# New work tables, a gate-and-up-first tail, single output transfers and a reordered first GpSimd stage in a scan plus mixture-of-experts kernel

## The edit

Four things change. The output of a chunk, four transfers of 32 KB issued together, is now put in a list, and one transfer of the list is issued behind each later transpose; what is left goes at the end. In the part of the plan behind the last scan stage, down matmuls take the age 10.0 in place of about -11, so that gate and up matmuls that are ready go first. On GpSimd, `p_parts` is cut in two, and in the first stage its second half runs behind the low half of the tanh. The numbers that `plan()` uses are new, among them the list of weight pieces whose high half VectorE makes in place of ScalarE. `TH_ON_VECTOR` is 0, so that the branches that it guards are never taken.

```diff
--- before.py
+++ after.py
@@ -270,7 +270,7 @@
             def end_of(*item):
                 return done.get(item, FAR)
 
-            issued, pipe = [], [4.0]
+            issued, pipe, tail = [], [4.0], [False]
 
             def landing(j):
                 while len(issued) <= j:
@@ -309,7 +309,7 @@
                             ready = max(ready, end_of("finish", f - 1, 1))
                         if f == 0:
                             ready = max([ready] + [end_of("lo", p) for p in range(split_for_tile(g * GT + i))])
-                        out.append((n + DOWN_AGE, 0.324, ready, ("down", f, g, i)))
+                        out.append((n + (TAIL_DOWN_AGE if tail[0] else DOWN_AGE), 0.324, ready, ("down", f, g, i)))
                 elif engine == "scalar":
                     p = nxt["hi"]
                     while p in ON_VECTOR:
@@ -413,6 +413,7 @@
                 c, i, k = T // STG, T % STG, T % 4
                 stage = stages[T]
                 scan = T < NC * STG
+                tail[:] = [not scan]
                 if 1 <= c <= NC and i == 0:
                     ready_f[c - 1] = t + 1.6
                 for link, at in enumerate(ROUTE_AT):
@@ -422,7 +423,7 @@
                         if link == LINKS - 1:
                             comb_f[c - 1] = t + 1.0
                 if scan:
-                    fill("vector", stage[EARLY], t + (0.40, 0.14, 0.14, 0.65)[k], t + SQUARE_AT, SPARE[0])
+                    fill("vector", stage[EARLY], t + (0.40, 0.14, 0.14, 0.65)[k], t + (TH_AT if T < TH_ON_VECTOR else SQUARE_AT), SPARE[0])
                     clock["vector"] = max(clock["vector"], t + SQUARE_AT) + 0.42
                     free = t + (1.43, 1.14, 0.99, 1.40)[k]
                     fill("scalar", stage[ONACT], free, t + span + 0.26, SPARE[1])
@@ -440,12 +441,14 @@
             assert nxt["finish"][0] == NC, nxt
             return stages, [item for _, _, item in sorted(sync)]
 
-        LENGTHS, LENGTH_BY_K = [1.834, 2.243, 2.163, 2.086], [0.221, -0.0, -0.069, -0.14]
-        ON_VECTOR = [21, 22, 51, 54, 59]
-        DOWN_LATER, SPLIT_LEAD, DOWN_AGE, LOW_AGE = 3.18, 1.224, -10.555, 0.977
-        PATIENCE = {"vector": -0.015, "scalar": 0.154, "tensor": 0.152}
-        SPARE, COUPLE_AT, SQUARE_AT = [0.168, -0.013, 0.155, 0.216], 0.647, 1.309
+        LENGTHS, LENGTH_BY_K = [1.864, 2.243, 2.22, 2.086], [0.146, 0.079, -0.133, -0.066]
+        ON_VECTOR = [0, 1, 2, 15, 22, 45, 51, 54, 58]
+        DOWN_LATER, SPLIT_LEAD, DOWN_AGE, LOW_AGE = 3.161, 1.232, -11.596, 0.775
+        PATIENCE = {"vector": -0.345, "scalar": 0.199, "tensor": 0.199}
+        SPARE, COUPLE_AT, SQUARE_AT = [0.143, -0.111, 0.098, 0.253], 0.764, 1.307
         TRACE = 0
+        TH_AT = 0.463
+        TAIL_DOWN_AGE, TH_ON_VECTOR = 10.0, 0
         STAGES, SYNC = plan()
 
         block = ctx.enter_context(nc.Block())
@@ -487,10 +490,10 @@
 
             outs = out.rearrange("b (c s) h -> c s b h", s=SPC)
 
-            def send(c):
-                sp.wait_ge(res_ok, c + 1)
-                for s in range(SPC):
-                    sp.dma_start(outs[c, s], x_tok[s * B:(s + 1) * B, c, :]).then_inc(out_sent, 16)
+            def send(c, s):
+                if s == 0:
+                    sp.wait_ge(res_ok, c + 1)
+                sp.dma_start(outs[c, s], x_tok[s * B:(s + 1) * B, c, :]).then_inc(out_sent, 16)
 
             def turn(f, g):
                 sp.wait_ge(hlo_ok, LOWS * (NG * f + g + 1))
@@ -499,13 +502,18 @@
                 sp.dma_start_transpose(hidT[:, g, :, :], hid16[:, g, :, :].rearrange("p a c -> p (a c)"))\
                     .then_inc(hidT_in[g], 16)
 
+            rows = []
             for kind, n, g in SYNC:
                 if kind == "load":
                     load(n)
                 elif kind == "turn":
                     turn(n, g)
+                    if rows:
+                        send(*rows.pop(0))
                 else:
-                    send(n)
+                    rows += [(n, s) for s in range(SPC)]
+            for c, s in rows:
+                send(c, s)
             sp.wait_ge(out_sent, 16 * NC * SPC)
 
 
@@ -522,20 +530,21 @@
             add, sub = ALU.add, ALU.subtract
             tt = nc.gpsimd.tensor_tensor
 
+            def p_less(c, s):
+                pool.wait_ge(p_now_ok, c * SPC + s + 1)
+                tt(d_less_p[:, :, :], drive_now[:, :, s, :], p_now[:, :, :], sub).then_inc(dlp_ok, 1)
+
             def p_parts(c, s):
-
-                done = c * SPC + s
-                d = drive_now[:, :, s, :]
-                pool.wait_ge(p_now_ok, done + 1)
-                tt(d_less_p[:, :, :], d, p_now[:, :, :], sub).then_inc(dlp_ok, 1)
-                pool.wait_ge(p_by_ok, 4 * (done + 1))
-                tt(p_part[:, 0:3, :, :], d[:, None, :, :].to_broadcast([P, 3, NH, B]), p_by[:, :, :, :], sub)\
-                    .then_inc(p_part_ok, 1)
+                pool.wait_ge(p_by_ok, 4 * (c * SPC + s + 1))
+                tt(p_part[:, 0:3, :, :], drive_now[:, None, :, s, :].to_broadcast([P, 3, NH, B]), p_by[:, :, :, :],
+                   sub).then_inc(p_part_ok, 1)
 
             def sums(c, s, k):
                 n, done = c * STG + 4 * s + k, c * SPC + s
 
                 def tanh_low():
+                    if n < TH_ON_VECTOR:
+                        return
                     pool.wait_ge(th_ok, n + 1)
                     tt(th_lo[:, :, :], th[:, :, :], th_hi[:, :, :], sub).then_inc(th_lo_ok, 1)
 
@@ -544,6 +553,8 @@
                     pool.wait_ge(dlp_ok, done + 1)
                     tt(x_first[:, :, :], arg(s, 0), d_less_p[:, :, :], add).then_inc(x_first_ok, 1)
                 tanh_low()
+                if done == 0 and k == 0:
+                    p_parts(0, 0)
                 if k == 0:
                     pool.wait_ge(q_by_ok, 4 * (done + 1))
                     pool.wait_ge(p_part_ok, done + 1)
@@ -559,8 +570,10 @@
                 else:
                     if s == SPC - 1:
                         pool.wait_ge(drive_now_ok, c + 1)
+                        p_less(c + 1, 0)
                         p_parts(c + 1, 0)
                     else:
+                        p_less(c, s + 1)
                         p_parts(c, s + 1)
 
             def q_low(c, s):
@@ -584,7 +597,7 @@
             nc.gpsimd.memset(drive[:, NC - 1, :, :, :], 0.0).then_inc(consts_ok, 1)
 
             pool.wait_ge(drive_ok, NH)
-            p_parts(0, 0)
+            p_less(0, 0)
             chunk(0)
             for c in range(1, NC):
                 chunk(c)
@@ -732,6 +745,9 @@
 
             def before_coupling(c, s, k):
                 n, done = c * STG + 4 * s + k, c * SPC + s
+                if n < TH_ON_VECTOR:
+                    dve.wait_ge(th_ok, n + 1)
+                    tt(th_lo[:, :, :], th[:, :, :], th_hi[:, :, :], ALU.subtract).then_inc(th_lo_ok, 1)
                 dve.wait_ge(sq_ok, n + 1)
                 stt(out=cubic[:, :, :], in0=sq[:, :, :], scalar=-CUBE[k], in1=arg(s, k), op0=ALU.add, op1=ALU.mult)\
                     .then_inc(cubic_ok, 1)
```

## The computation

```python
def derivative(q, p, drive):                    # coupling (256, 256), bias (256)
    dq = q - q ** 3 / 3.0 - p + drive + jnp.tanh(q) @ coupling.T + bias
    dp = EPSILON * (q + ALPHA - BETA * p)
    return dq, dp

def step(q, p, drive):                          # RK4, DT = 0.01, clipped to +-20
    ...
    return q_next, p_next

(_, _), h = jax.lax.scan(step, (cond, cond), swapaxes(x, 0, 1))     # x: (32, 32, 256)

tok = h.reshape(-1, 256)
shared = silu(tok @ ws_gate) * (tok @ ws_up) @ ws_down               # 512 wide
topw, topi = top_k(softmax(tok @ router_w), 4)                       # 32 experts
combine = scatter(topi, topw / topw.sum(-1))
hmid = silu(einsum('th,ehi->eti', tok, w_gate)) * einsum('th,ehi->eti', tok, w_up)   # 96 wide
routed = einsum('eti,te,eih->th', hmid, combine, w_down)
out = x + shared + routed
```

## Where the time went without the edit

| | |
|---|---|
| time, median of 3 runs (lowest to highest) | 330.42 us (329.92 to 330.56) |
| the profiled execution: time, span | 332.04 us, 330.3 us |
| mean granted TensorE clock | 0.99 |
| TensorE (PE) busy | 282.8 us, 86% |
| VectorE (DVE) busy | 254.7 us, 77% |
| ScalarE (ACT) busy | 223.0 us, 68% |
| GpSimd (POOL) busy | 142.9 us, 43% |
| chain that ended last, by engine | PE 43%, DVE 23%, DMA 10%, ACT 9%, issue 7%, SPq 4% |

### One profiled run, no edit

One profiled execution on the slowest core, in us unless ns is written; L12 is line 12 of the kernel. 1 busy time (PEld: TensorE's weight loads), 2 busy tenths in 40 slices (PEclk: granted clock), 3 DMA queues, 4 the chain that ended last, 5 costly groups with the idle time before them and its releaser, 6 DMA issues.

```text
span 330.3 us, 8848 instructions
## 1 busy us (share of the span) xinstructions
PE 282.8 (86%) x2711; PEld 157.8 (48%) x2711; DVE 254.7 (77%) x1116; ACT 223.0 (68%) x1031; POOL 142.9 (43%) x364
## 2 busy tenths in 40 slices
PE   2335489949899899999999999999999998999992
PEld 1223244525455455556545655555555554554441
DVE  1787889998799777878887779777977796775541
ACT  5889989895757667776775767776776675752220
POOL 3565645463345455555544535454554453510000
PEclk9999999987999999999999999999999999999999
DMA  5999851722422461333143123611444233323532
GB/s 154 249 245 253 275 174 33 152 41 67 50 47 62 85 78 23 79 66 68 32 81 66 35 57 72 83 35 34 80 77 55 34 77 69 65 43 69 100 64 48
DMA packets 83347, 28.68 MB, mean 87 GB/s; under 512 B 76866, under 2 KB 82788, under 8 KB 83300
## 3 DMA queue, kind: packets, MB, share of 16 engines
q1 hardware_dynamic: 83300, 28.13, 42.4%
HBM read 12.39 MB, written 1.05 MB: 41 GB/s over the span
## 4 chain that ended last, share of the span: by engine, by line
PE 43%; DVE 23%; DMA 10%; ACT 9%; issue 7%; SPq 4%; POOL 2%; DVEq 0%; ACTq 0%; POOLq 0%
PE ps_gate L946 11%; PE ps_up L946 11%; PE ps_out L981 9%; DMA hidT<-hid 9%; DVE ps_up L849 6%; PE ps_out L983 5%; DVE hid L859 3%; SPq L493 2%; DVE y L764 2%; DVE ps_cube L736 2%; DMA stage_g<-in_L_ffn_w_gate_dram 1%; PE ps_scan L938 1%; POOL th_lo L540 1%; ACT wg_hi L664 1%; DVE base L756 1%
## 5 line engine op out<-in xcount | busy, mean ns | idle before, releaser
L981 PE MATMUL ps_out<-wd,hidT 128*128 128x512 f16 x224 | 79.6, 384 | 8.7 <-DMA hidT<-hid 7.9
L540 POOL TENSOR_TENSOR th_lo<-th,th_hi 128x64 f16<-128x64 f32 x128 | 43.5, 340 | 98.3 <-ACT th L625 97.7
L849 DVE SCALAR_TENSOR_TENSOR ps_up<-ps_up,comb,silu 128x96 f32<-128x96 f32 (+2 forms) x288 | 72.6, 305 | 8.8 <-PE ps_up L946 8.6
L983 PE MATMUL ps_out<-wd,hidT 128*128 128x256 f16 x224 | 61.7, 275 | 0.0
L624 ACT ACTIVATE th_hi<-y 128x64 f16<-128x64 f32 x96 | 24.6, 256 | 53.6 <-DVE y L764 52.3
L933 PE MATMUL ps_scan<-th_hi,coup_hi 128*128 128x32 f16 x256 | 44.1, 181 | 16.0 <-ACT th_hi L624 14.4
L938 PE MATMUL ps_scan<-th_lo,coup_hi 128*128 128x32 f16 x256 | 42.9, 181 | 13.2 <-POOL th_lo L540 12.7
L934 PE MATMUL ps_scan<-th_hi,coup_hi 128*128 128x32 f16 x256 | 43.2, 178 | 0.0
L935 PE MATMUL ps_scan<-th_hi,coup_lo 128*128 128x32 f16 x256 | 43.2, 178 | 0.0
L936 PE MATMUL ps_scan<-th_hi,coup_lo 128*128 128x32 f16 x256 | 43.2, 178 | 0.0
L946 PE MATMUL ps_gate<-wg_hi,tok_hi 128*128 128x512 f16 x112 | 43.1, 385 | 0.1
(11 more groups left out here) (106 smaller groups left out, 715.7 us busy)
## 6 DMA issues: line engine op xcount, KB each, us to landing
stage_g<-in_L_ffn_w_gate_dram SPq DMA_DIRECT2D x8, 384.0 KB, 6.2
stage_u<-in_L_ffn_w_up_dram SPq DMA_DIRECT2D x8, 384.0 KB, 6.5
stage_d<-in_L_ffn_w_down_dram SPq DMA_DIRECT2D x4, 768.0 KB, 6.4
out_dram<-x_tok SPq DMA_DIRECT2D x32, 32.0 KB, 1.8
x_tok<-in_x_dram SPq DMA_DIRECT2D x4, 224.0 KB, 6.2
hidT<-hid SPq DMA_TRANSPOSE x56, 3.1
stage_g<-in_L_ffn_ws_gate_dram SPq DMA_DIRECT2D x2, 256.0 KB, 5.5
stage_u<-in_L_ffn_ws_up_dram SPq DMA_DIRECT2D x2, 256.0 KB, 3.1
```

The lines of the kernel that those rows point to most:

```text
L540: tt(th_lo[:, :, :], th[:, :, :], th_hi[:, :, :], sub).then_inc(th_lo_ok, 1)
L849: last = stt(out=up_bank(n)[:, a:b], in0=up_bank(n)[:, a:b], scalar=CSCALE if e is None else comb[:, f % 2, e:e + 1], in1=silu_slot(n)[:, ...
L981: mm(ps_out[:, :], hidT[:, g, i, :], wd[:, tile, :, :].rearrange("p a h -> p (a h)"), start=(g == 0 and i == 0), stop=False, skip_group_ch ...
L983: last = mm(ps_out[:, H:2 * H], hidT[:, g, GT + i, :], wd[:, tile, 0, :], start=False, stop=final, skip_group_check=True)
```

## On the chip

Faster: a run takes 1.3% less time than it did.

| | before | after |
|---|---|---|
| median | 330.49 us | 326.50 us |
| lowest to highest of 6 runs | 329.92 to 331.44 us | 325.86 to 326.89 us |
| ratio, 95% interval | | 0.9872 [0.9852, 0.9892] |
| profiled execution: time, span | 332.04 us, 330.3 us | 326.51 us, 324.7 us |
| mean granted TensorE clock | 0.99 | 0.986 |

The change saves 4.0 us, 1.3%. The two profiles lie 5.6 us apart, more than the medians: the profiled execution of before took 1.5 us more than its median, so shares read from the two traces add up to 5.6 us.

A forecast was written before the change was run, and what follows sets the result against it. The prediction took TensorE to bound the kernel from about 60 us on, with the order of work setting the end in the tail. It summed 330.4 - 2.8 - 0.7 - 0.5 = 326.4 us, range 323.0 to 329.9 us.

The forecast's parts named there:

- The tail: After the last scan stage: gate and up first lets last transposes land during down groups, saving 2.8 of 3.4 us waits.
- The start: First scan stage: moved weight pieces and part sum shorten it by 1 to 1.5 us, 0.7 us counted as saved.
- its two readings: Before first tanh, two weight pieces hold ScalarE 0.94 us; GpSimd reaches tanh's low half after its part sum, gap 0.66 us.
- Under the scan: Between start and tail: single transfers shorten transpose waits, new tables rearrange all three waits; 0.5 us saved, within 2 us.
- The rival forecast: Middle of the kernel: new tables lengthen the 20.4 us of waits by about 5 us, giving 331.5 us; slower 0.13.

## Afterwards

### Why the prediction was right in its sum and wrong in three of its terms

The main cause first: the 4.0 us come from two parts of the change, each of which ends an idle time of TensorE, the engine that bounds the kernel. Gate and up first behind the scan's end, and output transfers issued one at a time, put alone into the kernel before, took 325.7 us where the whole change took 326.5 us and the kernel before 330.5 us (331.6 us beside that run). The new tables and GpSimd's new order are worth nothing: with the old tables the kernel took 326.1 us, with the old GpSimd order 326.2 us.

The forecast was 326.4 us, a sum of 2.8 us for the tail, 0.7 us for the start and 0.5 us (within 2 us either way) for everything under the scan. The sum came out to within 0.1 us by luck: the term for the stretch under the scan was much too small (putting four transfers back together there cost 2.7 us), and the other two were too large (by the traces the tail gave 2.1 us, and of the start nothing was left).

*The tail (2.8 us forecast): the mechanism held, with two things missed.* The step said that TensorE's 3.4 us of waits on the last transposes would go, with VectorE's multiplications as the next limit. The waits on transposes did go: in the trace after there is none behind the scan's end. But TensorE's idle time there fell only to 1.3 us, 2.1 us less, and the pace of VectorE's multiplications has little part in it. With the down matmuls late, the chunk before is finished late, and the first down group of the last chunk may not write the accumulator until VectorE has added that chunk up (in the kernel before that addition was over at 302.98 us, and TensorE did not wait for it). VectorE's timeline after shows two products between the two halves of that addition, which are lines 882 and 885; they hold it up by 0.31 us (310.36 to 310.67) of the 1.34 us that TensorE waits:

```profile
309.94 0.42 DVE L882 TENSOR_TENSOR part<-ps_out,x_tok 128x256 f32<-128x256 f32 x1 [1.41 <-PE ps_out L999]
310.28 0.49 DVE L865 SCALAR_TENSOR_TENSOR ps_up<-ps_up,silu 128x128 f32<-128x128 f32 x2
310.67 0.41 DVE L885 TENSOR_TENSOR x_tok<-ps_out,part 128x256 f32<-128x256 f32 x1
...
311.24 0.38 PE L997 MATMUL ps_out<-wd,hidT 128*128 128x512 f16 x1 [1.34 <-DVE x_tok L885]
```

By runs the order is worth more than those 2.1 us: with the old tail order put back alone the kernel took 329.5 us, 3.0 us more. A wait of 2.88 us on the last transpose stood there, and behind it the last down group ran partly at half the clock, 2.29 us (321.19 to 323.48) where the kernel before took 1.47 us (324.59 to 326.06).

*The start (0.7 us forecast): failed, and one of its two readings was wrong.* The step expected a first scan stage shorter by 1 to 1.5 us, from weight pieces moved off ScalarE and a part sum of GpSimd moved behind the low half of tanh, and took half of that to the end of the kernel. The gap of 0.66 us ahead of a low half, which it put down to the part sum, was a wait for the third stage's tanh on ScalarE; the part sum stood 4.8 us earlier. These are rows of GpSimd's timeline before:

```profile
7.22 0.59 POOL L532 TENSOR_TENSOR p_part<-drive_now,p_by 128x192 f32<-128x192 f32 x1 [0.25 <-ACT p_part L631]
...
12.07 0.58 POOL L540 TENSOR_TENSOR th_lo<-th,th_hi 128x64 f16<-128x64 f32 x1 [0.69 <-ACT th L625]
```

The first stages are shorter by 0.5 us (third stage at 11.22 in place of 11.75 us). With GpSimd's new order and the old tables the first low half came 0.56 us earlier (7.48 in place of 8.04 us), and the second stage was still at 10.01 us, as before: ScalarE stood first at two weight pieces, for which it had waited until 9.02 us. By the ninth stage nothing of the lead is left (23.86 against 23.71 us), and there too ScalarE waited for a weight, right ahead of the tanh:

```profile
23.29 0.52 ACT L677 ACTIVATE wu_hi<-stage_u 128x384 f16<-128x384 f32 x1 [0.41 <-DMA stage_u<-in_L_ffn_w_up_dram]
```

So at these two places the arriving weights set the pace. At the 17th stage the kernel leads again by 0.69 us, and at 101 us the two are level; what took this second lead stays open. The kernel with only the two parts keeps the old first stage, and is as fast as any.

*Under the scan (0.5 us forecast): the sign held, the size did not.* The step lumped the transfers and the tables together. The transfers alone carry it: with four together again the kernel took 329.2 us, 2.7 us more, five times the term. TensorE's waits on transposes there were 4.5 us before, 2.3 us after, and 5.0 us with the four together. The tables were given the uncertainty of 2 us, and moved nothing.

Why do four transfers cost that much? SyncE works through one list in order, and the transposes are in it. A transfer there waits for the chunk's finished sum, then each takes 0.3 to 0.7 us of SyncE's time and the fourth up to 1.6 us, so a tile that is ready meanwhile is transposed up to some 2 us later (with the four put back: ready at 273.26, issued at 275.30 us, 2.04 us; in the kernel before: 2.10, 1.92 and 0.81 us at its three long waits). With a thirty-second of the bytes, the rest of the output left unwritten, the time stayed at 329.2 us, the four still took 2.85 us on SyncE, and the transpose behind them landed in 3.05 us as with the full bytes: it is the place in the list, not the data, that costs. The Trainium skill, DMA: Bandwidth & Descriptors, section "Anatomy of one DMA — SWDGE (gpsimd) path", says of semaphore waits that they happen on the issuing sequencer before dispatch, while the DMA engines just consume their queues. For the transfers that SyncE issues here the trace agrees: with the four put back, SyncE issued nothing from 270.06 us on, and issued the first of them at 272.33 us, when the addition that it waits for had ended at 272.32 us. The same section's fit for data movement on that path, bytes over 436 GB/s, would by an estimate from that page make the 31 KB that were left out worth 0.07 us a transfer; the runs agree that bytes hardly count, with 329.19 us (1 KB each) against 329.21 us (32 KB each).

*The rival forecast (new tables lengthen the middle waits by 5 us, 331.5 us) did not come.* The waits that it named, on transposes and on the two halves of tanh, summed to 20.4 us before and to 17.4 us after.

How does the gain divide? The kernel with the two parts alone has the tables of the kernel before, and its profiled execution is 5.7 us shorter. Its scan is level up to the 32nd stage, falls 0.45 us behind, wins 1.2 to 1.3 us at each of the three places where TensorE waited before for a transpose behind four transfers, and ends 3.46 us earlier; the tail has the other 2.2 us. With either part undone the kernel is 2.7 to 3.4 us slower, which together is more than the whole gain (4.0 us in the comparison of the result, 5.4 us where the unchanged kernel took 331.55 and the two fastest 326.1 and 326.2 us). The slow clock in the last group, 0.8 us, appeared with the old tail order and not in the trace before, and would account for a part; the rest stays open, as neither part was run quite alone.

### What to carry to other kernels

Look at what stands ahead of a critical transfer in its issuing engine's list: small transfers that nobody waits for belong one by one behind the ones that are waited for, and fewer bytes in them did not help here. At a kernel's end, order the work by the length of the chain that still follows it: work with a long tail of other engines behind it goes first, and work that needs only the last engine goes last. Then see what the delayed work was itself holding up, here an accumulator.

### What the runs showed of the hardware

The issue of a small transfer is not of constant length: of four in a row on SyncE, the first three took 0.32 to 0.42 us each, and the fourth 1.58 us in one run, though its transfer was no larger; with 1 KB in place of 32 KB the fourth took 1.55 us. In another group, of the kernel before, the fourth took 0.42 us; why stays open.

A single wait near the end can cost more than its own length. With the old tail order, behind a wait of 2.88 us, the granted TensorE clock was 0.62 on average from 321 to 324 us, and a pair of down matmuls took 0.64 us (321.99 to 322.63) in place of 0.34 us (321.19 to 321.53), the pace of the 1.2 GHz level in place of 2.4 GHz; the fall came during the third matmul, 0.3 to 0.6 us after TensorE had resumed. Behind the wait of 1.93 us in the kernel before, the last group ran at the full clock. The Trainium skill, TensorE: Matmul & The Clock Gate, section "HAM oscillation — how this bites in real kernels", describes waits on DMA that leave the matmuls behind them at the lower clock; the trace of the run with the old tail order agrees, with 0.64 us against 0.34 us, though the first pair behind the wait still ran at the full pace.
